# Residual additions as identity matmuls into PSUM with ScalarE evictions, in a selective scan with a mixture of experts

### What is the reference?

```python
h = concat([tok(x), txt(x_txt)], axis=1)          # embeddings
h = h + scan(layernorm(h))                        # first residual addition
h = h + ffn(layernorm(h))                         # second: two shared experts, then top 2 of 8 routed

def scan(x):                                      # 16 states for each of 256 channels
    delta = softplus(x @ W_delta.T + b_delta)
    h = exp(d_t * A) * h + (d_t * x_t) * B_t      # for each t
    y_t = (h * C_t).sum(n) + D_param * x_t

def _ffn(x, w1, w2, w3):
    return silu(x @ w1.T) * (x @ w3.T) @ w2.T
out = sum over shared experts _ffn + sum over experts combine[:, e] * _ffn
```

### Which lines change?

Both residual additions leave VectorE. At ytrans and down, TensorE first multiplies h_all by the identity into the PSUM bank, then adds its other matmuls to it; the transposes of ytrans become matmuls by the identity. ScalarE copies the bank to h_all. ScalarE halves w2s in place once, behind its first ytrans copy, when the shared weights are in; TensorE's first down waits for that.

```diff
                 elif kind == "ytrans":   # TensorE
                     f = enter(x)
+                    taken(pe, ("embed", s - 1, k) if s else ("place", k))
                     pe.wait_ge(y_ready, DH * (s + 1))
                     for h in range(DH):
-                        last = nc.tensor.transpose(f[0:n, h * P:(h + 1) * P], yT[:, h, k * n:(k + 1) * n], ident[:, :])
+                        nc.tensor.matmul(f[0:n, h * P:(h + 1) * P], ident[0:n, 0:n],
+                                         h_all[0:n, tiles_of(s)[k], h * P:(h + 1) * P], start=True, stop=False)
+                        last = nc.tensor.matmul(f[0:n, h * P:(h + 1) * P], yT[:, h, k * n:(k + 1) * n], ident[:, :],
+                                                start=False, stop=True)
                     leave(x, last)
...
                     f = enter(x)         # TensorE, down
+                    if s == 0 and k == 0:
+                        pe.wait_ge(half_ready, 1)
+                    taken(pe, ("ytrans", s, k))
+                    nc.tensor.matmul(f[0:n, 0:D], ident[0:n, 0:n], h_all[0:n, tiles_of(s)[k], :], start=True, stop=False)
                     pe.wait_ge(gated_ready, NSH * KH * (s + 1))
                     for j in range(NSH * KH):
                         e, m = divmod(j, KH)
                         last = nc.tensor.matmul(f[0:n, 0:D], gated[:, j, k * n:(k + 1) * n], w2s[:, m, e, :],
-                                                start=(j == 0), stop=(j == NSH * KH - 1))
+                                                start=False, stop=(j == NSH * KH - 1))
                     leave(x, last)
...
+                elif kind in ("ytrans", "down"):   # ScalarE
+                    s, k = x[1:]
+                    n = rows_of(s)
+                    f = full(x)
+                    nc.scalar.copy(h_all[0:n, tiles_of(s)[k], :], f[0:n, 0:D]).then_inc(bank_free[bank_of(x)], 1)
+                    if kind == "ytrans" and s == 0 and k == 0:
+                        act.wait_ge(shared_in, 16 * SHARED_LOADS)
+                        nc.scalar.mul(w2s[:, :, :, :], w2s[:, :, :, :], 0.5).then_inc(half_ready, 1)
...
-                elif kind == "ytrans":             # VectorE
-                    v.tensor_tensor(h_all[0:n, t, :], h_all[0:n, t, :], f[0:n, 0:D], ALU.add).then_inc(bank_free[bank_of(x)], 1)
...
-                elif kind == "down":               # VectorE
-                    v.scalar_tensor_tensor(h_all[0:n, t, :], f[0:n, 0:D], 0.5, h_all[0:n, t, :],
-                                           ALU.mult, ALU.add).then_inc(bank_free[bank_of(x)], 1)
```

More of the change, by code:

```diff
@@ L391, in embed_scan_moe @@
         gated_ready = sem("gated_ready")
+        half_ready = sem("half_ready")
         hc_ready = sem("hc_ready")
@@ L1287, in item @@
                     v.tensor_tensor(dxs(s, h), zed(s, h), xT[:, s % 2, h, 0:WIDTH[s]], ALU.mult).then_inc(dx_ready, 1)
-                elif kind == "ytrans":
[L1289 to L1292, removed]
-                    v.tensor_tensor(h_all[0:n, t, :], h_all[0:n, t, :], f[0:n, 0:D], ALU.add).then_inc(bank_free[bank_of(x)], 1)
                 elif kind == "stats2":
@@ L1314, in item @@
                     dve.sem_inc(gated_ready, 1)
-                elif kind == "down":
[L1316 to L1319, removed]
-                    v.scalar_tensor_tensor(h_all[0:n, t, :], f[0:n, 0:D], 0.5, h_all[0:n, t, :],
-                                           ALU.mult, ALU.add).then_inc(bank_free[bank_of(x)], 1)
                 elif kind == "choose":
```

### What did one profiled run look like?

The page is one execution under the profiler, slowest core; times in us unless marked ns, Lnnn a source line. Parts: engine busy times, 40 slices in busy tenths (PEclk is TensorE's granted clock), DMA queues, the critical chain, the costliest instruction groups (busy, mean ns, idle before and its releaser), DMA issues.

```text
span 758.9 us, 8347 instructions
## 1 busy us (share of the span) xinstructions
PE 585.2 (77%) x2190; PEld 326.7 (43%) x2190; DVE 434.0 (57%) x672; ACT 253.9 (33%) x521; POOL 368.2 (49%) x355
## 2 busy tenths in 40 slices
PE   3851756775699857869397499928999999999992
PEld 2520424442243622327132264624666666666651
DVE  4248769998899986999789736201222222222220
ACT  0356464435634366333433121002222222222220
POOL 3118677674956656658645406751333223322331
PEclk9965675897799987989799599968999999999997
DMA  5035799424051430616200079631222322232221
GB/s 146 1 98 113 202 302 253 98 88 103 13 112 55 111 66 3 134 46 144 66 1 0 0 256 368 225 121 29 46 43 43 54 43 42 45 55 42 42 43 23
DMA packets 44017, 69.75 MB, mean 92 GB/s; under 512 B 6246, under 2 KB 31591, under 8 KB 43585
## 3 DMA queue, kind: packets, MB, share of 16 engines
q1 hardware_dynamic: 33566, 57.85, 28.2%
q0 software_dynamic: 8624, 10.36, 8.3%
q10 hardware_dynamic: 1778, 0.96, 0.5%
HBM read 35.35 MB, written 17.85 MB: 70 GB/s over the span
## 4 chain that ended last, share of the span: by engine, by line
PE 45%; DVE 24%; issue 15%; POOL 7%; ACT 4%; DMA 2%; DVEq 1%; SPq 1%; POOLq 0%; ACTq 0%
PE psum L885 18%; PE psum L904 9%; DVE ring L1168 8%; DVE ring L1184 7%; POOL sorted_x L679 5%; DVE gated L1311 3%; PE psum L786 2%; PE psum L894 2%; DVE tanh_h L1304 2%; PE psum L856 2%; PE psum L721 2%; PE psum L824 1%; PE psum L846 1%; PE psum L875 1%; PE psum L743 1%
## 5 line engine op out<-in xcount | busy, mean ns | idle before, releaser
L626 POOL TENSOR_TENSOR ring<-ring,bc 128x512 f32<-128x512 f32 (+1 forms) x144 | 208.6, 1454 | 105.7 <-DVE ring L1184 88.8
L1184 DVE TENSOR_TENSOR_SCAN ring<-psum,after_image,ring 128x512 f32<-128x512 f32 x128 | 163.4, 1277 | 16.8 <-ACT psum L963 9.4
L963 ACT ACTIVATE psum<-repeated,a_neg 128x512 f32<-128x512 f32 (+1 forms) x160 | 99.0, 627 | 141.9 <-DVE ring L1184 141.6
L608 POOL DMA_INDIRECT out<-ry,aim x39 | 61.2, 1569 | 163.0 <-ACT ry L1103 151.0
L1168 DVE TENSOR_TENSOR ring<-repeated,bc 128x512 f32<-128x512 f32 x128 | 100.3, 784 | 5.2 <-issue 5.2
L1391 DVE TENSOR_TENSOR rgate<-rsilu,psum 128x512 f32<-128x512 f32 x39 | 26.8, 688 | 128.5 <-PE psum L885 128.5
L721 PE MATMUL psum<-ring,red 128*32 128x512 f32 (+1 forms) x320 | 50.7, 705 | 53.8 <-POOL ring L626 53.6
L885 PE MATMUL psum<-w1r,xgT 128*128 x156 | 75.6, 608 | 1.7 <-issue 1.5
L904 PE MATMUL psum<-w2r,rgT 128*128 x312 | 73.9, 380 | 1.5 <-DVE rgT L1395 1.5
L885 PE MATMUL psum<-w3r,xgT 128*128 x156 | 73.5, 593 | 0.0
L846 PE MATMUL psum<-x2T,w1s 128*128 128x512 f32 (+1 forms) x160 | 70.0, 563 | 4.4 <-DVE tanh_h L1304 4.1
(11 more groups left out here) (157 smaller groups left out, 683.5 us busy)
## 6 DMA issues: line engine op xcount, KB each, us to landing
repeated<-steps_in SPq DMA_DIRECT2D x32, 512.0 KB, 8.7
bc<-bc_rows SPq DMA_DIRECT2D x16, 512.0 KB, 4.1
sorted_x<-x_all SPq DMA_DIRECT2D x1, 5418.0 KB, 28.6
xg<-sorted_x SPq DMA_DIRECT2D x40, 129.0 KB, 2.5
w1r<-in_w SPq DMA_DIRECT2D x8, 512.0 KB, 7.3
w3r<-in_w SPq DMA_DIRECT2D x8, 512.0 KB, 11.1
w2r<-in_w SPq DMA_DIRECT2D x8, 512.0 KB, 11.6
out<-h_all SPq DMA_DIRECT2D x4, 512.0 KB
```

The source lines that it names most:

```text
L608: pool.indirect_dma_start(a["out"], bass.IndirectOffsetOnAxis(ap=aim[:, j:j + 1], axis=0), ry[:, j % 2, :], None, bounds_check=TOKENS + SP ...
L626: nc.gpsimd.tensor_tensor(r, r, c, ALU.mult).then_inc(hc_ready, 1)
L963: ins = nc.scalar.activation(out, src, ACT.Exp, scale=a_neg[:, h, j, q:q + 1])
L1184: v.tensor_tensor_scan(r, decay[i % 2][:, 0:len(js) * WIDTH[s]], r, start, ALU.mult, ALU.add).then_inc(state_ready, 1)
```

### How fast was the old version?

| | us |
|---|---|
| median of three runs | 763.26 (760.98 to 765.96) |
| the profiled execution | 760.7 |
| its span on the core | 758.9 |
| VectorE busy / ScalarE busy / TensorE busy | 434.0 / 253.9 / 585.2 |
| VectorE busy in 220 to 310 us (scan) | 79.1 of 90 |
| ScalarE busy in 220 to 310 us (scan) | 42.2 of 90 |
| TensorE busy in 220 to 310 us (scan) | 72.3 of 90 |
| TensorE busy in 520 to 759 us (routed experts) | 224.3 of 239 |
| exponential on ScalarE, 128x512, mean of one | 0.627 |

### What was expected?

VectorE was taken to set the pace during the scan, with TensorE on the chain behind it. Terms -13.6 + 10 + 4.5 + 1 gave about +2 us: 765.5 us, range 754 to 778.

### What happened to the run time?

The edit cost 3.1% of the run time.

The changed kernel took 787.94 us, the median of six runs (781.77 to 793.86), against 762.98 us for the kernel before (760.85 to 765.96). The ratio is 1.031 (95% interval 1.0272 to 1.0348), 24 us by the ratio and 25 by the medians. (The ratio leaves out the 793.86 us, a slow run; the median of the other five is 785.52 us.) The profiled execution took 790.37 us, with a span of 788.6 us, so its trace shows 29.7 us more than the trace of before, a little more than the medians do.

What follows compares the result with a forecast made beforehand.

Steps and rivals of the forecast that it cites:

- ScalarE waits for the load of w2s in the middle of the scan: In the scan, ScalarE's halving waits for the load landing at 109.6 us; ScalarE about 12 us late, 10 us lost.
- a scan step that VectorE has in hand: In the scan at ScalarE's stall: VectorE has one step ready, some 2 us, before it lacks decays.
- 13.6 us to be won in the scan: In the scan: 9.6 us of VectorE work removed and 4 us of waits won, 13.6 us together.
- 4 us of its waits for the transposes: In the scan: of VectorE's waits of 4.9 and 2.6 us at the additions, 4 us counted as won.
- TensorE's new matmuls behind the scan: Behind the scan: eight identity matmuls of 128 columns add 1.9 us, four of 256 columns add 2.0 us.
- All behind the scan: Behind the scan: TensorE's identity matmuls, and ScalarE's copy with the gates' exponential behind it, together add 4.5 us.
- the gates' exponential and the copy ahead of it: Behind the scan: a ScalarE copy replaces the 0.42 us addition, the gates' exponential now behind it; 0.5 us or more.
- the 1 us forecast for ScalarE's waits in the other segments: In the other segments: ScalarE's new waits add 1 us.
- Its lower end: Whole kernel: step in hand and vanishing waits halve the stall's cost, all other gains hold; 754 us.

### Why was the prediction wrong?

The forecast was about 2 us more than before, 765.5 us, with 778 as its upper end. The kernel took 787.94 us, 25 us more than the 762.98 of the kernel before.

**The main cause: ScalarE waits for the load of w2s in the middle of the scan.** It has to halve the down weights behind its first new copy, when their load has just been issued. In the changed kernel's trace it stood idle for 9.57 us until the load had landed, halved for 1.91 us, and VectorE had no decay for 12.70 us. With this halving alone added to the kernel before, it took 775.64 us, a ratio of 1.0166, that is 12.7 us. With the halving moved to a later place, the changed kernel took 775.03 us where it had taken 787.94. That is 12.9 us by the medians and 9 us by the ratios to the kernel before (1.031 and 1.0189). So the halving makes between two fifths and a little over half of the loss; the two moved additions, each by itself, cost 6 and 4.5 us. The prediction had this mechanism, the load's time and the halving's 2 us right, and sized it 10 us, since it took off 2 us for a scan step that VectorE has in hand. At this place it had none: with the halving late, VectorE already waited 1.22 us for the very same decay, as ScalarE had just spent 2.08 us on a normalization. So the full delay went through: between steps 6 and 13 of segment 1 the changed kernel fell back by 12.1 us, and with the halving late by 0.5, which leaves 11.6. The Trainium skill says in "TensorE: Matmul & The Clock Gate", in the table that opens the page, that ScalarE's queue is a strict FIFO. The trace agrees: the four transposes for xT were through on TensorE by 103.7 us, and ScalarE copied them at 113.88.

**The step that failed: 13.6 us to be won in the scan.** The forecast took 9.6 us of removed VectorE work and 4 us of its waits for the transposes as a gain, and put TensorE's new matmuls at nothing within the scan; it charged them only behind it. That VectorE would be rid of its work was right (309.2 to 299.7 us busy in the scan, in the kernel with both additions moved there, the halving late and the rest as before the change). But that kernel took 763.12 us, a ratio of 1.0001, and started its last scan step within 0.1 us of the kernel before: nothing was won. The second addition alone did win 3.3 us in the scan. Up to the start of segment 3 the lag (how much later a scan step starts than in the kernel before) falls by a third of a microsecond at each removed operation, 1.3 us in all; 2.1 us come at steps 5 to 7 there, where TensorE had waited 2.04 us before for VectorE's addition, and where its granted clock was 1.00 in place of 0.79. At the first addition the longer TensorE work took more than the move gave. With only TensorE's new matmuls put in, and VectorE still adding, the last scan step came 11.6 us later than before, and the kernel took 776.28 us, 14 us more. With the addition moved to ScalarE as well, the lag grew by 4.8 us in the scan and the kernel took 768.3 us. So the move itself was worth 7 to 8 us, not far from the 9.5 that the forecast has for it (5.5 of work, 4 of waits), and the matmuls ate it. (In these two profiles 3.3 and 1.7 us of the lag stand at one wait where TensorE's granted clock was lower, 0.65 and 0.81 against 1.00.) Nor did VectorE's waits go away with the bank. It had waited 7.5 us for the transposes and 9.4 us for decays; with only the first addition moved it waited 27.6 us, for decays and for ScalarE's copies, and these copies waited 12.0 us for TensorE. ScalarE is in the same ring of dependences: it issues the next decay only behind the copy.

**The term that was mis-sized: TensorE's new matmuls behind the scan.** The prediction counted 0.24 us for an identity matmul of 128 columns, as for a transpose, and let the old transposes stand at their price. But the transposes too became plain matmuls. A float32 transpose is one row in the trace, a plain float32 matmul two: the multiplications of yT are 72 rows in the changed kernel, for 36 rows of transposes before. Behind the scan the granted clock was 0.50 in both traces at that place (431.8 to 433.7 and 452.5 to 458.4 us), its lower level of 1.2 GHz; eight transposes took 1.94 us, 0.24 each, and the sixteen matmuls in their place 6.67 us, most of them 0.43 each. The term was 4.7 us where 1.9 had been forecast. The Trainium skill says in "FP8 and Floating Point Precision", under "TensorE Precision Notes", that true float32 goes through the array in four passes. The trace agrees: 0.43 us at 1.2 GHz are 516 cycles for 128 columns, about four for each, and a transpose takes 1.94 / 8 us, 291 cycles, a little over two.

**All behind the scan: 4.5 us forecast, 8.9 us measured.** 4.7 us are the matmuls of ytrans. Then 2.7 us arise from the first identity matmul of down to the copy of the logits (15.2 us against 12.6): 0.9 of them are the two identity matmuls, as forecast, and the other 1.8 were missed. They come from ScalarE's order: it normalizes only when its copies of two downs are out, and TensorE waits 2.5 us for it; before, VectorE stood at those banks and ScalarE was free. (About 0.9 us of this came back as the downs' own matmuls took 6.9 us where they had taken 7.8, at a granted clock of 1.00 against 0.90.) From there to the scatter another 1.1 us, 0.9 for two more identity matmuls and 0.2 for the gates' exponential and the copy ahead of it, where 1.0 and 0.5 had been forecast. The last 0.5 us arise later, in the scatter and the routed experts. With all behind the scan as before the change, the time from the last scan step to the end was back at 332.9 us (332.8 before the change, 341.7 in the changed kernel).

**The rest.** Moved alone, the first addition costs 6 us (768.3 us, ratio 1.008) and the second 4.5 (767.25 us, ratio 1.0062). With the halving (1.66%) they make 3.08%, against 3.1% for the change. Of the four terms, -13.6, 10, 4.5 and 1 us, the first came out at about 0, the second at 11.6 and the third at 8.9; the 1 us forecast for ScalarE's waits in the other segments can't be told from these runs by itself. The changed kernel's profile is 29.7 us longer than that of before; of the 9.2 us beyond these 20.5, 8.1 stand at three places where TensorE's granted clock was lower than before (they are listed in the last section). The range was too narrow, since it put the uncertainty on the stall and none on the 13.6 us gain. Its lower end doesn't follow from its terms either: with the stall halved and the rest kept they give -3.1 us, about 760 us and not 754.

### What carries over to other kernels?

A wait that the busiest engine spends at a PSUM bank is not won by giving the bank to another engine, if the bank is now filled later and if that engine feeds the busiest one in order: ask what fills the bank, who issues the next operand, and what now stands ahead of it. An engine that is not the busiest is not free for that: TensorE's new matmuls cost 8 to 12 us of a scan that VectorE paces. A one-off preparation goes where its load has long landed; here that alone was worth 9 to 13 us of a loss of 25. Accumulating a float32 residual by identity matmul is not the price of a transpose: count the rows of both forms in the trace before moving one into the other, and leave such a move out where nothing waits for VectorE.

### What did the hardware show beside?

The granted clock makes differences of some microseconds that look like effects of the change. The changed kernel was 2.9 us late at the first scan step, with the same instructions ahead of it as in the kernel before. Rows of the view by windows, up to and a bit past ScalarE's last preparation there (us, busy times, then the granted clock), of before and of after:

```profile
28.00:41.00 13.00, 7.00 (x40) 5.28 (x38) 3.46 (x14) 6.48 (x23) 0.89 (x2) 0.94 0.08 17
```

```profile
28.00:44.00 16.00, 9.93 (x37) 7.30 (x35) 3.50 (x14) 6.29 (x22) 0.89 (x2) 0.73 0.07 15
```

TensorE needed 9.9 us for the work that took 7.0, at a granted clock of 0.73 against 0.94. The six other kernels of this study, with no change ahead of that place either, were 0.0, 0.1, 0.6, 3.0, 3.1 and 3.8 us late there in their profiles. In the same way VectorE's wait for the first tanh within segment 4 was 3.42 us before, at a granted clock of 1.00 from 375 to 383 us, and 6.99 us after, at 0.63 from 392 to 403.4 us:

```profile
401.47 0.69 DVE L1315 SCALAR_TENSOR_TENSOR tanh_h<-tanh_h,psum 128x512 f32<-128x512 f32 x1 [6.99 <-ACT tanh_h L1107]
```

At the first tanh within segment 3 it was 3.81 us before, at 0.87 from 293.5 to 301.1 us, and 5.39 us after, at 0.66 from 308.9 to 318.2. The three places make 2.9, 3.6 and 1.6 us. With the halving late, that wait in segment 3 was 2.04 us, at a clock of 1.00, and all waits for tanh in the scan were 6.3 us, below the 7.2 of the kernel before, so the 13.1 us of the changed kernel's profile aren't a fixed price of the moved additions. This may also be behind the changed kernel's wide spread of 12 us over six runs. The long stall alone doesn't bring the lower level: with the halving alone in the kernel before, the wait at the first tanh within segment 4 was 3.42 us, at a clock of 1.00, and with TensorE's new matmuls alone, without the stall, it was 6.69 us. Why the clock was lower in some profiles stays open. The clock can also hide a gain or a loss: that the scan took as long as before in the kernel with both additions moved and the halving late is read from one profile, and the interval of its ratio leaves 2 us to either side.
